# Sums of squares for the output norm: a transposing reduce on VectorE and one matmul, instead of eight one-column matmuls a head

### What is the reference?

```python
q = rmsnorm((x @ Wq).reshape(B, T, H, D), q_rms_w)
k = rmsnorm((x @ Wk).reshape(B, T, H, D), k_rms_w)
v = (x @ Wv).reshape(B, T, H, D)
scores = einsum('bthd,bshd->bhts', q, k) / sqrt(D) + bias     # alibi, causal
y = einsum('bhts,bshd->bhtd', softmax(scores), v)
y = y * rsqrt(mean(y * y, axis=-1) + eps) * subln_w           # the output norm, over D = 128
x = x + y.transpose(0, 2, 1, 3).reshape(B, T, H * D) @ Wproj
```

### What was edited?

The squares of a half (128 partitions of D by 512 tokens) go through one VectorE reduce that transposes every 32x32 block and sums it over the former partitions: `y_q` then holds, for each block of 32 tokens, four partial sums, one for each group of 32 partitions. `fold` is a 128x128 matrix with a one wherever row and column agree modulo 32; one matmul with it adds the four groups and puts the sums on all partitions. `y_norm` takes each group of 32 partitions from its own column, in four instructions.

```diff
+        y_q = sb("y_q", [P, 4 * TB])
+        fold = sb("fold", [P, P])
...
-                need(act, s_yss, h)
+                need(act, s_yq, 2 * (h - 1) + half + 1)
                 act.activation(ysq[:, half_columns(half)], ps[:, Y_BANK[half], :], ACT.Square).then_inc(s_ysq, 1)
...
             dve.wait_ge(s_const, 3)
+            lanes = ident[:, :].rearrange("p (q a) -> p a q", q=4)
+            dve.tensor_reduce(fold[:, 0:32], lanes, AX_X, ALU.add).then_inc(s_fold, 1)
+            dve.wait_ge(s_fold, 1)
+            for q in range(1, 4):
+                last = dve.tensor_copy(fold[:, 32 * q:32 * (q + 1)], fold[:, 0:32])
+            last.then_inc(s_fold, 1)
...
+            def y_quads(h, half):
+
+                dve.wait_ge(s_ysq, 2 * h + half + 1)
+                need(dve, s_yss, h)
+                dve.tensor_reduce(y_q[:, half * 4 * HB:(half + 1) * 4 * HB],
+                                  ysq[:, half_columns(half)].rearrange("p (j a) -> p j a", a=32), AX_X, ALU.add,
+                                  apply_transpose=True).then_inc(s_yq, 1)
...
-                for half in halves:
-                    last = dve.scalar_tensor_tensor(y_t[:, half_blocks(half)], y_sums(last_head, half), 1.0 / D,
-                                                    y_e[:, half_blocks(half)], ALU.mult, ALU.add)
+                blocks = slice(HB * halves[0], HB * (halves[-1] + 1))
+                sums = y_sums(last_head, halves).rearrange("p (b q) -> p b q", q=4)
+                for q in range(4):
+                    rows = slice(32 * q, 32 * (q + 1))
+                    last = dve.scalar_tensor_tensor(y_t[rows, blocks], sums[rows, :, q], 1.0 / D, y_e[rows, blocks],
+                                                    ALU.mult, ALU.add)
...
                     if att and t == 7:
                         y_lo(i, 0)
                         pt_lo(i, t, (1,))
+                        y_quads(i, 0)
...
                     if prev and t == 2:
                         y_lo(i - 1, 1)
+                        y_quads(i - 1, 1)
...
-                for b in range(HB):
-                    tb = half * HB + b
-                    last = pe.matmul(y_sums(last_head, half)[:, b:b + 1], ysq[:, tb * P:(tb + 1) * P], ones[:, :],
-                                     start=True, stop=True)
-                if half or last_head:
-                    last.then_inc(s_yss, 1)
+                pe.wait_ge(s_yq, 2 * h + halves[-1] + 1)
+                pe.matmul(y_sums(last_head, halves), fold[:, :], y_q[:, 4 * HB * halves[0]:4 * HB * (halves[-1] + 1)],
+                          start=True, stop=True).then_inc(s_yss, 1)
...
                     if prev and t == 3:
-                        for half in ((0, 1) if att else (1,)):
-                            sum_squares(i - 1, half, not att)
+                        sum_squares(i - 1, (0, 1) if att else (1,), not att)
```

More of the change, by code:

```diff
@@ L139, in macaron_kernel @@
         y_f = sb("y_f", [P, TB])
-        ones = sb("ones", [P, 1])
+        y_q = sb("y_q", [P, 4 * TB])
+        fold = sb("fold", [P, P])
         neg_max = sb("neg_max", [P, 2, TB])
@@ L167, in macaron_kernel, with y_sums @@
         scores = ps[:, 0:2, :].rearrange("p a t -> p (a t)")
-        def y_sums(last_head, half):
-            return ps[:, half if last_head else X_BANK[0], half * HB:(half + 1) * HB]
+        def y_sums(last_head, halves):
+            return ps[:, halves[0] if last_head else X_BANK[0], 4 * HB * halves[0]:4 * HB * (halves[-1] + 1)]
         s_x = [sem(f"s_x{i}") for i in range(2)]
@@ L208, in macaron_kernel @@
         s_ylo, s_ye, s_yt, s_pjadd = sem("s_ylo"), sem("s_ye"), sem("s_yt"), sem("s_pjadd")
+        s_fold, s_yq = sem("s_fold"), sem("s_yq")
         s_lgT = sem("s_lgT")
@@ L367, in _ @@
             pool.memset(slope_step[:, :], SLOPE_STEP)
-            pool.memset(ones[:, :], 1.0)
             pool.memset(lower[:, :, :], 1.0).then_inc(s_zeroed, 1)
@@ L1176, in values, with sum_squares @@
                     last.then_inc(s_pv, 1)
[L1178 to L1182, removed]
+            def sum_squares(h, halves, last_head):
+                if not last_head:
                     pe.wait_ge(s_ylo, 2 * (h + 1))
-                for b in range(HB):
-                    tb = half * HB + b
-                    last = pe.matmul(y_sums(last_head, half)[:, b:b + 1], ysq[:, tb * P:(tb + 1) * P], ones[:, :],
-                                     start=True, stop=True)
-                if half or last_head:
-                    last.then_inc(s_yss, 1)
+                pe.wait_ge(s_yq, 2 * h + halves[-1] + 1)
+                pe.matmul(y_sums(last_head, halves), fold[:, :], y_q[:, 4 * HB * halves[0]:4 * HB * (halves[-1] + 1)],
+                          start=True, stop=True).then_inc(s_yss, 1)
             def transpose_half(use, half, ready, count, blocks):
@@ L1240, in body @@
                     if prev and not att and t == 2:
-                        sum_squares(i - 1, 0, True)
+                        sum_squares(i - 1, (0,), True)
                     if prev:
```

### Where does the old version spend its time?

The page is one execution under the profiler, slowest core; times in us unless marked ns, Lnnn a source line. Parts: engine busy times, 40 slices in busy tenths (PEclk is TensorE's granted clock), DMA queues, the critical chain, the costliest instruction groups (busy, mean ns, idle before and its releaser), DMA issues.

```text
span 750.6 us, 14007 instructions
## 1 busy us (share of the span) xinstructions
PE 708.4 (94%) x4748; PEld 660.6 (88%) x4748; DVE 494.5 (66%) x1168; ACT 459.4 (61%) x1024; POOL 249.6 (33%) x156
## 2 busy tenths in 40 slices
PE   3899987999999999999999999999999999689997
PEld 2688876889999999999999999999999998668886
DVE  6856774466675756758485675847667585676665
ACT  5433364576686767767677676767768674544332
POOL 6300005345443533535344444534534330200000
PEclk9999997899999999999999999999999998999999
DMA  6100000000010000000000000000000000100000
GB/s 193 55 1 21 1 1 21 1 22 8 22 29 9 21 7 21 7 28 21 7 21 7 21 24 11 21 7 21 7 1 6 9 1 0 45 1 1 1 29 28
DMA packets 11392, 14.24 MB, mean 19 GB/s; under 512 B 1528, under 2 KB 8792, under 8 KB 11360
## 3 DMA queue, kind: packets, MB, share of 16 engines
q1 hardware_dynamic: 11360, 13.82, 6.0%
HBM read 12.72 MB, written 1.05 MB: 18 GB/s over the span
## 4 chain that ended last, share of the span: by engine, by line
PE 84%; DVE 8%; ACT 4%; issue 2%; POOL 1%; DMA 0%; DVEq 0%; ACTq 0%
PE ps L1140 18%; PE ps L1172 13%; PE ps L1121 13%; PE ps L1037 11%; PE ps L1150 8%; PE ps L1085 6%; PE ps L1214 5%; PE ps L1195 4%; PE ps L1186 4%; PE ps L1073 1%; DVE srow L723 1%; DVE bn L707 1%; DVE pT_lo L834 1%; DVE pT_lo L903 1%; DVE x L947 1%
## 5 line engine op out<-in xcount | busy, mean ns | idle before, releaser
L903 DVE TENSOR_TENSOR pT_lo<-ps,pT_hi 128x512 fp32r<-128x512 f32 (+1 forms) x192 | 101.7, 550 | 95.4 <-ACT pT_hi L598 95.4
L422 POOL TENSOR_TENSOR sq<-qkv 128x1024 f32<-128x1024 f32 x32 | 60.6, 1894 | 208.0 <-ACT qkv L592 208.0
L585 ACT ACTIVATE srow<-srow,neg_max 128x128 f32<-128x128 f32 (+7 forms) x128 | 98.9, 773 | 33.1 <-DVE neg_max L892 33.0
L592 ACT ACTIVATE qkv<-ps 128x384 f32<-128x384 f32 x128 | 62.5, 488 | 91.7 <-PE ps L1140 89.7
L1121 PE MATMUL ps<-kT,qT_hi 128*128 128x512 f32 (+3 forms) x384 | 111.2, 371 | 3.9 <-DVE qT_lo L908 2.8
L892 DVE CUSTOM_DVE_ANT_0 srow<-ps,alibi 128x128 f32<-128x128 f32 (+7 forms) x128 | 96.2, 752 | 6.7 <-issue 6.5
L598 ACT ACTIVATE pT_hi<-ps 128x512 fp32r<-128x512 f32 (+1 forms) x192 | 86.4, 485 | 11.1 <-PE ps L1150 10.2
L1140 PE MATMUL ps<-w_hi,xT_hi 128*128 128x384 f32 x256 | 90.7, 354 | 1.4 <-DVE xT_lo L731 1.4
L1172 PE MATMUL ps<-pT_hi,v_hi 128*128 128x256 f32 x320 | 90.0, 281 | 1.5 <-DVE pT_lo L903 1.5
L1172 PE MATMUL ps<-pT_lo,v_hi 128*128 128x256 f32 x320 | 90.0, 281 | 0.0
L1172 PE MATMUL ps<-pT_hi,v_lo 128*128 128x256 f32 x320 | 89.9, 281 | 0.0
(11 more groups left out here) (150 smaller groups left out, 1733.9 us busy)
## 6 DMA issues: line engine op xcount, KB each, us to landing
raw<-w_qkv SPq DMA_DIRECT2D x16, 384.0 KB, 3.0
raw<-w_proj SPq DMA_DIRECT2D x16, 128.0 KB, 2.0
raw<-w_down SPq DMA_DIRECT2D x2, 768.0 KB, 6.5
x<-x_in SPq DMA_DIRECT2D x2, 512.0 KB, 4.0
out<-x SPq DMA_DIRECT2D x2, 512.0 KB, 2.9
srow<-w_up_a SPq DMA_DIRECT2D x1, 792.0 KB, 5.1
alibi<-w_up_b SPq DMA_DIRECT2D x1, 792.0 KB, 6.7
raw<-w_down SPq DMA_DIRECT2D x2, 24.0 KB, 6.6
```

The lines of the kernel that those rows point to most:

```text
L422: pool.tensor_tensor(sq[:, :, :], qk, qk, ALU.mult).then_inc(s_sq, 1)
L585: act.activation(row, row, ACT.Exp, bias=neg_max[:, par, t:t + 1], scale=-1.0, accum_out=row_sum[:, par, t:t + 1]).then_inc(s_exp, 1)
L592: act.activation(qkv[:, tb, :], ps[:, M_BANK + tb % 2, 0:3 * D], ACT.Copy).then_inc(s_row, 1)
L903: dve.tensor_tensor(pair_part(pT_lo, t, b0, nb), chunk_bank(t, c, nb), pair_part(pT_hi, t, b0, nb).bitcast(F32), ALU.subtract).then_inc(s_ ...
```

### How long did it take before?

| what | before |
|---|---|
| time, median of 3 runs | 750.45 us (750.07 to 750.85) |
| span of the profiled execution | 750.6 us |
| TensorE matmul, busy | 708.4 us (94%) |
| VectorE busy | 494.5 us (66%) |
| ScalarE busy | 459.4 us (61%) |
| GpSimd busy | 249.6 us (33%) |
| chain that ended last, by engine | PE 84%, DVE 8%, ACT 4%, issue 2% |

### What did the forecast say?

TensorE was taken to bound the loop over heads, with little room in the hand-overs between engines; 0.25 us kept a head, times 15, gave 4 us less: 746.5 us, range 737 to 755.

### Did it help?

New time over old: 0.9913, so faster.

The changed kernel takes 744.28 us (median of 4 runs, 742.78 to 746.8) where the kernel before took 750.65 us beside it (median of 4, 750.07 to 752.78): a ratio of 0.9913, 95% interval 0.9887 to 0.994, or about 6.4 us less. The profiled execution spans 741.8 us. The granted TensorE clock of the two profiles is 0.981 after and 0.978 before, as means over the span. Part of a difference of a few us can be the clock: in the later runs of the kernel before, those at 0.986 took 746.5 to 748.0 us and those at 0.978 took 750.5 to 753.1.

A forecast was written before the change was run, and what follows sets the result against it.

The forecast's parts named there:

- TensorE alone would give 25 us: Loop over heads: if only TensorE counted, 15 or 16 heads of 1.6 us freed would give 25 us.
- nearly all of it would be lost: At TensorE's reader of block 6's bias step: 1.6 us earlier, it waits, losing nearly all the gain.
- the reduce takes as long with the transpose as without: VectorE, two transposing reduces a head over 128x512: each assumed to take the plain reduce's 0.68 us.
- the way to the other side: Transposing doubles the reduce to 1.35 us; chain ends 0.4 us too late per head: 756 us. Slower by over 0.2%: 0.25.
- the score of block 7 decides: TensorE's reader of block 6's bias step, starting at 410.13 before, must wait for that step, now ending at 409.9.
- a delay of 0.7 us carried down the chain: Second reduce delays block 5's bias step 0.7 us, then exponential, copies and block 6's bias step, 409.2 to 409.9.
- The forecast of 0.25 us a head: Gain expected to remain in each head after the waits: 0.25 us, times 15, 4 us.
- Two readings on the rest of the chain: After block 6's exponential: VectorE works without a pause until 421.0; TensorE's use of the last product leaves 0.37 us.
- the first reduce is free: First reduce of a head: delays only work that has some 0.8 us of room.
- VectorE has idle time enough: Loop over heads: VectorE and ScalarE are busy about two thirds of the time.
- the 0.25 us estimated for it: TensorE, per head: one fold matmul of 32 columns, 0.25 us, replaces eight one-column matmuls of 1.84 us.
- the fold was free, as the prediction had it: Kernel start: the fold's construction falls into VectorE's wait for x and costs nothing.

### Why was the prediction right?

**The main cause.** The change gains 6.4 us (744.28 against 750.65) of the 23.4 us that it frees on TensorE in 15 heads. It takes 1.56 us a head off TensorE (1.70 to 0.14 us from the start of the sums to the next transposes), but 1.12 us of it is given back as waits of two score matmuls for VectorE's bias steps, 0.69 us at block 6 and 0.43 us at block 7. What is left is 0.44 us a head: 32.39 us from one head's sums to the next head's before, 31.95 after. Over the 13 heads between, that is 5.7 us; the other 0.7 us lies within the interval of the measurement.

Two things make the loss, and the score of block 7 shows both. Before, it started 0.94 us after the end of the bias step of block 6; after, it starts 0.06 us behind that end, so it had 0.88 us of room, and 1.56 us was freed. And the reduce of the second half, which stands in VectorE's order ahead of the bias step of block 5, makes the bias step of block 6 0.45 us later. The room of 0.88 us less 0.45 us is 0.43 us, the gain of a head. With that reduce cut to 32 of its 512 columns the kernel took 736.35 us, 7.9 us less than the changed kernel; with the reduce of the first half cut in the same way, the same amount of work elsewhere, it took 745.01 us, no gain.

**That TensorE alone would give 25 us, and that nearly all of it would be lost.** The removal was sized well: 1.6 us a head forecast, 1.56 measured. The old matmuls were on the path in full: in the kernel before, TensorE waited once in the loop (180 to 620 us), 0.4 us. Most of the saving is lost, but less than forecast: 1.12 of 1.56 us, where 0.25 of 1.6 was to be kept. What the kernel would take if TensorE alone counted, no run shows.

**That the reduce takes as long with the transpose as without.** Right: 0.70 us for 128x512, where a plain reduce of 128x512, in groups of 8, takes 0.68. So the way to the other side, a reduce twice as long and 756 us, did not come about. The Trainium skill, Vector Engine (DVE) Microarchitecture Reference, section 3.8 The reshape front-end and per-opcode configuration, says that the transposing array is pipelined to keep up one element per cycle per lane; the trace agrees, the transposing reduce of 512 columns taking 0.02 us more than the plain one. With the second reduce issued twice the kernel took 755.86 us, but that this is close to 756 is in part chance: a head took 0.16 us longer than before (32.55 against 32.39), where the forecast had 0.4 us.

**That the score of block 7 decides, by a delay of 0.7 us carried down the chain.** The forecast moved the end of the bias step of block 6 from 409.2 to 409.9, which leaves 0.23 us ahead of the score of block 7, which starts at 410.13 before; the forecast was 0.25 us a head. The mechanism and the place that decides were right; the size of the delay was off. Measured from the start of the sums on TensorE in each kernel:

| start | before | after | moved |
|---|---|---|---|
| bias step of block 5 | -0.30 | 0.31 | 0.61 later |
| exponential of block 5 | 0.70 | 1.31 | 0.61 later |
| score of block 6 | 2.20 | 1.33 | 0.87 earlier |
| ScalarE's logarithm of the norm | 2.14 | 2.62 | 0.48 later |
| bias step of block 6 | 3.93 | 4.38 | 0.45 later |
| exponential of block 6 | 5.68 | 5.51 | 0.17 earlier |
| score of block 7 | 5.95 | 5.53 | 0.42 earlier |
| last low part | 16.22 | 15.90 | 0.32 earlier |
| its use on TensorE | 17.19 | 16.79 | 0.40 earlier |

The reduce enters with 0.61 us, not 0.7, and only 0.45 us arrives at the bias step of block 6. One part of the difference is lost ahead of the logarithm, which before started at 406.32, right behind VectorE's norm step, which in turn had waited 1.14 us for TensorE's late sums; that wait is gone. With 0.45 in place of 0.7 the exponential of block 6 starts earlier than before rather than 0.09 us later, and the rest of the chain moves with it, which the forecast had staying where it was. The forecast of 0.25 us a head thus became 0.44 us. It was taken 15 times for 4 us, and the trace has it 13 times for 5.7 us; that these two errors work against each other is luck.

Two readings on the rest of the chain did not hold, and nothing came of them. VectorE does not work there without a pause: before, it waited 0.86 us for ScalarE's copies at 411.50. And the room ahead of the last product, given as 0.37 us, was 0.29 us; 0.21 us of it is left after, so it was not what limited.

**What the prediction passed over.** The larger wait lies at the score of block 6, 0.69 us, and it does not change the sum. The bias step of block 6 stands behind VectorE's low parts, which end at 402.39, while that score starts at 399.26; what TensorE had not waited there it would have waited at block 7. This is read from the order in the trace, and no run takes away that wait alone. With the second reduce small the wait at block 6 falls from 0.69 to 0.18 us and that at block 7 stays at 0.43, because both bias steps come earlier together: from the score of block 6, which now starts at the end of one bias step, TensorE needs 3.75 us to the score of block 7 (406.38 to 410.13 before), and from the end of that bias step to the end of the next VectorE and ScalarE take 4.2 us. Between the two lie an exponential, a copy, the norm's factor, two copies and two low parts, each behind the last. That another order of ScalarE's work would shorten this stretch was not tried.

The forecast also counted only the reduces on VectorE. The norm step, now four instructions, takes 0.69 us in place of 0.23. It ended at 400.08, and the logarithm that reads it started at 400.55, so it cost nothing there.

**That the first reduce is free.** Right: cut to 32 of its 512 columns it gave nothing, 745.01 us against 744.28.

**That VectorE has idle time enough.** It does, and that is not what counts. With both reduces added and TensorE's matmuls kept, the kernel took 749.82 us against 750.51: 1.4 us of VectorE a head were free as long as TensorE was the later side. They cost only beside the faster TensorE.

### What carries over to other kernels?

When work is taken off the engine that bounds a loop, look for the next waits that this engine passes with little room. What is saved beyond that room is lost, and the room itself shrinks when the moved work delays what is waited for: here 1.56 us was freed ahead of a score that had 0.88 us of room, the moved work took 0.45 us of that, and 0.44 us a head was kept. Work moved to a half-idle engine is priced by what stands behind it in that engine's order, not by the engine's share: 0.5 us less of VectorE's work gained 0.5 us a head ahead of a bias step and nothing at another place in the head. A run with the added work alone, and one with it in each place made small, tell this apart with a few lines of change.

### What did the runs show of the hardware?

VectorE summed over partitions, in groups of 32, in a single instruction: 128x512 to 128x16 in 0.70 us, and 128x32 to 128x1 in 0.20 us. The instruction is recorded as `TRANSPOSE_TENSOR_REDUCE`. The Trainium skill, VectorE: DVE Perf Modes, section Why `tensor_reduce` can't reduce along partition axis, says that each lane is a pipeline without a path to the others and that such a reduction is not to be had on VectorE; the trace differs within blocks of 32 partitions, and there the measurement decides.

The fold matmul, which adds the four groups, was cheaper than the 0.25 us estimated for it: the next transposes started 0.14 us after it. Three copies of 128x32 that build the fold took 1.84 to 1.97 us each at the start of the kernel, where the reduce of 128x128 just ahead of them took 0.37 us. They overlap each other and end at 4.52 us, and two memsets on GpSimd of 0.95 us each run from 2.60 to 4.44 us; whether these hold the copies up no run shows. The first norm statistics still began at 4.29 us (4.42 us before), so the fold was free, as the prediction had it.
